# Cross-attention and FP4 feed-forward on eight cores: keys loaded as stacks instead of bounced through HBM, fp32 products instead of split ones, constant products only at the start

## The chip, the cores and the metric

The program runs on all 8 cores of one Trainium2 chip. Each core takes 4 of the 32 batches and shares nothing with the others; the weights are loaded by every core. The time is the device time of the slowest core in microseconds, lower is better.

## The reference

```python
x = x + relu(softmax(q k^T + mask) v @ wo_w.T + wo_b)   # q = layernorm(x), k = v = ctx, 16 heads of 16
x = x + fp4(silu(xn @ fp4(w_gate).T) * (xn @ fp4(w_up).T)) @ fp4(w_down).T   # xn = fp4(layernorm(x))

def fp4(t):                       # blocks of 16 along the last dimension
    scale = max(max|t| / 6, 1e-12)
    return nearest of {0, .5, 1, 1.5, 2, 3, 4, 6} to |t| / scale, with sign, * scale
```

x is 32 x 100 x 256, ctx 32 x 361 x 256, the inner width 704, everything fp32. The mask is all zeros here, and the kernel branches on that once.

## The kernel before

Each core works on batches 0 to 3 in four stages that overlap: loads and the split of keys and queries; a maximum over the keys for each of 16 heads; scores, exponentials and attention; the feed-forward part in 8 units (a batch and one half of the inner width). The order of all work on every engine is a list written out by hand; an engine takes its list strictly from the top, and the five lists meet at semaphores.

**Scores.** fp32 precision comes from fp16 pairs. `high_keys` (ScalarE, L511) rounds a batch's keys to fp16, `low_keys` (GpSimd, L381) subtracts to get the rest. TensorE wants them three to a stack of 96 rows (high, low, high) for each pair of heads, and the cores' partitions can't be rearranged in place: `spill_keys` and `spill_queries` (SyncE, L246) write both parts to HBM, `stack_keys` and `stack_queries` (L249) read them back onto the rows of `key_stack` and `query_stack`. For batch 0 the maxima come straight from the high parts (L1211), for batches 1 to 3 from the stacks (L1206). `max_scores` rotates over 3 banks of PSUM, and `read_max` (VectorE, L759) reduces each one. `scores` (L1237) makes two products into one of 2 banks, `exponentials` (ScalarE, L546) reads it. `attend` (L1133), `sum_rows` (L1089), `turn_reciprocals` (L1100) and `project` (L1110) finish a batch.

**Weights.** Each of three matrices is brought to the FP4 grid (maxima L784 and grid L802 on VectorE; ratio L385, rounding L404 and products with the scale L418 on GpSimd; three passes L558, L561, L563 on ScalarE), as a high and a low part of type fp32r, whose products take one pass. `turn_weights` (L1081) transposes both parts in 8 pieces for each matrix, and `w_copy` (L568) copies each to SBUF.

**Feed-forward.** A product is three fp32r products (`split_product`, L1141). `gate_up` makes 12 of 352 columns for a unit, `down` 9 of 256.

**Constant products.** `fill_turn_bank` (L1045) multiplies a tile of ones: 30 times before batch 1's maxima, 20 times ahead of the first `attend`, once ahead of each of the 24 pieces of weights; `max_scores` has one more (L1204) ahead of each product of batches 1 and 2. Nobody reads them.

```python
if b in (1, 2):
    nc.tensor.matmul(dst, ones[:, 0:S], ones[:, 0:L], start=True, stop=True)
```

## Time and profile before

| | us |
|---|---|
| time, median of 3 runs | 139.75 (138.7 to 140.15) |
| time of the profiled execution | 139.19 |
| span of its slowest core, core 5 | 137.1 |
| spans of the eight cores | 133.7 to 137.1 |
| TensorE / VectorE / ScalarE / GpSimd busy in that span | 109.5 / 95.2 / 73.2 / 70.7 |
| time around the span (139.19 - 137.1) | 2.09 |

The span runs from the first to the last instruction of a core. Busy time of TensorE counts the constant products too. PEclk in a row is the clock that TensorE was granted, 1.00 being 2.4 GHz and 0.50 being 1.2 GHz.

### The profile page before, as it was taken

Reading aid. Unit: us, or ns where it says so; the run is one execution under the profiler, and the core shown is the slowest. Engines: PE = TensorE matmul, PEld = TensorE weight load, DVE = VectorE, ACT = ScalarE, POOL = GpSimd, SP = SyncE. Lnnn points to the kernel's source line nnn. Section 1 sums busy time; section 2 is a strip of 40 time slices with the busy share of each in tenths; the row PEclk is TensorE's granted clock in tenths of the full one; section 3 lists DMA queues with packets and bytes.
Section 4 is the critical chain, followed back from the end, with each engine's and each line's share of the span. In section 5 each row is a group of like instructions: output and inputs, shape, how many; then the busy total and the mean of one; then the engine's idle time right before and its main releaser. Section 6 shows DMA issues by size and latency. Waiting matters only on the chain.

```text
span 137.1 us, 2979 instructions; the slowest of 8 cores (133.7 to 137.1 us)
## 1 busy us (share of the span) xinstructions
PE 109.5 (80%) x1127; PEld 81.5 (59%) x1127; DVE 95.2 (69%) x208; ACT 73.2 (53%) x145; POOL 70.7 (52%) x85
## 2 busy tenths in 40 slices
PE   0002548994199999999998999999999989799981
PEld 0001212452067568788775676878888878798881
DVE  2415899930079806696589898358789998999921
ACT  3026809649007706774457899785863356645310
POOL 3030994992004999009672212006958769999400
PEclk9999999999856999999999999999999999999999
DMA  2999689999934997459340000000000000001011
GB/s 57 265 296 322 221 99 234 211 149 216 178 91 67 259 174 271 130 124 191 56 123 5 0 0 5 1 5 0 7 0 0 5 0 5 0 0 33 28 33 35
DMA packets 11999, 13.35 MB, mean 97 GB/s; under 512 B 4104, under 2 KB 10448, under 8 KB 11984
## 3 DMA queue, kind: packets, MB, share of 16 engines
q1 hardware_dynamic: 11984, 13.14, 41.6%
q8 instruction: 10, 0.16, 0.5%
q14 instruction: 5, 0.04, 0.1%
HBM read 10.40 MB, written 2.71 MB: 96 GB/s over the span
## 4 chain that ended last, share of the span: by engine, by line
PE 44%; DMA 21%; DVE 13%; issue 6%; ACT 5%; POOL 5%; SPq 4%; ACTq 0%; POOLq 0%; DVEq 0%
PE psum L1141 9%; DMA key_t<-in_keys_t 7%; DMA query_rows<-q_lo 6%; PE psum L1237 6%; PE psum L1045 5%; PE psum L1204 5%; PE psum L1206 5%; PE psum L1133 5%; DMA key_stack<-key_rows 4%; DMA key_rows<-k_hi 3%; PE psum L1081 3%; PE psum L1110 3%; DVE w_raw L808 2%; PE psum L1089 2%; DVE w_g L814 2%
## 5 line engine op out<-in xcount | busy, mean ns | idle before, releaser
L759 DVE TENSOR_REDUCE neg_max<-psum 100x1 f32<-100x361 f32 x64 | 30.3, 522 | 14.0 <-PE psum L1206 13.8
L546 ACT ACTIVATE probs<-psum 128x400 f32<-128x400 f32 (+1 forms) x48 | 22.8, 507 | 15.2 <-PE psum L1237 15.0
L1045 PE MATMUL psum<-ones 128*128 128x361 f16 x74 | 17.6, 351 | 1.4 <-ACT wd_lo L568 0.8
L418 POOL TENSOR_TENSOR w_part_hi<-w_g,w_top 128x1536 fp32r<-128x1536 f32 (+1 forms) x3 | 8.2, 2738 | 18.1 <-DVE w_g L802 18.1
L1206 PE MATMUL psum<-key_stack,query_stack 96*100 96x361 f16 x48 | 16.7, 355 | 0.4 <-DVE neg_max L759 0.3
L1204 PE MATMUL psum<-ones 128*100 128x361 f16 x32 | 11.9, 373 | 4.9 <-DMA key_stack<-key_rows 4.9
L1237 PE MATMUL psum<-query_stack,key_stack 97*128 97x200 f16 (+1 forms) x96 | 15.0, 258 | 0.4 <-ACT probs L546 0.2
L1045 PEld LDWEIGHTS psum<-ones 128*128 128x128 f16 x74 | 7.8, 108 | 8.1 <-issue 4.6
L1237 PEld LDWEIGHTS psum<-query_stack,key_stack 97*128 97x128 f16 (+1 forms) x96 | 9.0, 113 | 4.3 <-ACT probs L546 1.3
L1141 PE MATMUL psum<-wgu_hi,x_hi 128*100 128x352 f32 x32 | 10.8, 338 | 0.0
L1211 PE MATMUL psum<-k_hi,q_hi 32*100 32x361 f16 x16 | 7.3, 531 | 4.3 <-DVE neg_max L759 2.5
L1133 PE MATMUL psum<-probs,val_ones 128*17 128x100 f32 (+1 forms) x384 | 10.6, 251 | 0.0
L1141 PE MATMUL psum<-wgu_lo,x_hi 128*100 128x352 f32 x32 | 10.3, 323 | 0.0
L1141 PE MATMUL psum<-wgu_hi,x_lo 128*100 128x352 f32 x32 | 10.3, 323 | 0.0
L1052 PE MATMUL psum<-ident,mask_sum 100*1 100x100 f32 x1 | 0.3, 322 | 11.2 <-ACT w_g L597 11.2
L385 POOL TENSOR_TENSOR w_raw<-w_raw,w_inv 128x1536 f32<-128x1536 f32 (+1 forms) x3 | 8.2, 2732 | 1.7 <-DVE w_inv L788 1.7
L426 POOL TENSOR_TENSOR x_ratio<-x_val,x_inv 100x256 f32<-100x256 f32 x4 | 2.5, 622 | 12.5 <-DVE x_inv L834 12.5
L1204 PEld LDWEIGHTS psum<-ones 128*100 128x100 f16 x32 | 4.5, 142 | 6.9 <-DMA key_stack<-key_rows 5.3
L1133 PEld LDWEIGHTS psum<-probs,val_ones 128*17 128x17 f32 (+1 forms) x384 | 7.8, 97 | 1.5 <-issue 0.6
L418 POOL TENSOR_TENSOR w_part_lo<-w_g,w_scale 128x1536 fp32r<-128x1536 f32 (+1 forms) x3 | 8.2, 2736 | 0.0
L1206 PEld LDWEIGHTS psum<-key_stack,query_stack 96*100 96x100 f16 x48 | 6.6, 138 | 2.2 <-DVE neg_max L759 1.0
L435 POOL TENSOR_TENSOR w_g<-w_g,h_scale 100x352 f32<-100x352 f32 x8 | 6.5, 811 | 2.7 <-DVE w_g L814 2.7
(110 smaller groups left out, 278.5 us busy)
## 6 DMA issues: line engine op xcount, KB each, us to landing
key_stack<-key_rows SPq DMA_DIRECT2D x12, 180.5 KB, 5.7
val_ones<-in_values SPq DMA_DIRECT2D x4, 408.0 KB, 4.1
key_t<-in_keys_t SPq DMA_DIRECT2D x4, 361.0 KB, 10.0
query_stack<-query_rows SPq DMA_DIRECT2D x12, 100.0 KB, 4.7
w_raw<-in_w_gate SPq DMA_DIRECT2D x1, 768.0 KB, 9.9
w_raw<-in_w_up SPq DMA_DIRECT2D x1, 768.0 KB, 11.9
key_rows<-k_hi SPq DMA_DIRECT2D x4, 180.5 KB, 5.6
key_rows<-k_lo SPq DMA_DIRECT2D x4, 180.5 KB, 7.1
```

Of the source, the lines that this page charges most:

```text
L385: nc.gpsimd.tensor_tensor(by_block(w_raw[i][:, :]), by_block(w_raw[i][:, :]), per_block(w_inv[i][:, :], P, w_n[i]), ALU.mult).then_inc(s[" ...
L418: nc.gpsimd.tensor_tensor(by_block(w_part[k][:, 0:w_n[i]]), by_block(w_g[i][:, :]), per_block((w_top, w_low)[k][i][:, :], P, w_n[i]), ALU. ...
L435: nc.gpsimd.tensor_tensor(by_block(deq[k][i][:, :]), by_block(grid[k][i][:, :]), per_block(scale[k][i][:, :], S, widths[k]), ALU.mult).the ...
L546: nc.scalar.activation(probs[kt][0:rows, j, :, :].rearrange("p g q -> p (g q)"), psum[0:rows, SCORE + n % 2, 0:GS * S], ACT.Exp).then_inc( ...
L759: nc.vector.tensor_reduce(neg_max[b % 2][:, h:h + 1], psum[0:S, MAXB + (H * b + h) % MAX_BANKS, 0:L], AX.X, ALU.max, negate=True).then_inc ...
L1045: nc.tensor.matmul(psum[:, TURN, 0:cols], ones[:, 0:P], ones[:, 0:cols], start=True, stop=True)
L1133: last = nc.tensor.matmul(att_bank[PAIR * j:PAIR * j + VW, g * S:(g + 1) * S], val_ones[b][0:rows, kt, h * VW:(h + 1) * VW], probs[kt][0:r ...
L1141: product = nc.tensor.matmul(dst, lhs(l, k), rhs(r, k), start=(first and i == 0), stop=(last and i == len(terms) - 1))
L1204: nc.tensor.matmul(dst, ones[:, 0:S], ones[:, 0:L], start=True, stop=True)
L1206: last = nc.tensor.matmul(dst, query_stack[0:SPLIT_ROWS, b % STACKS, a, c, :], key_stack[0:SPLIT_ROWS, b % STACKS, a, :], start=True, stop ...
L1211: last = nc.tensor.matmul(dst, q_hi[0][rows, half, c, :], k_hi[0][rows, half, :], start=True, stop=not masked)
L1237: last = nc.tensor.matmul(dst, key_stack[0:used, b % STACKS, a, n0:n0 + rows], query_stack[0:used, b % STACKS, a, :, :].rearrange("p c q - ...
```

## The change

Seven things change together.

1. The host lays the keys out as stacks of 96 rows (three copies in fp32), and SyncE loads them in two halves for each batch into `key_3`. `high_keys` rounds all 96 rows straight into `key_stack`; `low_keys` subtracts on rows 0 to 31 alone, 7 halves on GpSimd and the first on VectorE. There are no spills and no stack reads. Queries: `high_queries` and `low_queries` fill `q_parts`, TensorE turns its three parts with fp16 products, `mask_queries` copies them from PSUM into `query_stack`.
2. x and the mask are loaded in shares of 96 and 4 rows, and batch 0 of x comes first by itself.
3. Weights, x and h keep one fp32 part. The products of `gate_product`, `up_product` and `down` are plain fp32 ones (4 of 352 columns for a unit, 3 of 256). `turn_weights` has 4 pieces for each matrix. `low_x` and `low_h` are gone.
4. ScalarE's three passes for the weights become one (`w_abs`), and VectorE takes the maximum (`w_magic`).
5. Silu becomes a Tanh on ScalarE and one more product on VectorE (`gated`).
6. The maxima have 2 banks of PSUM instead of 3; the exponentials' results have 6 buffers instead of 3; gate and up products have more banks.
7. The constant products are 20 at the start, ahead of `turn_queries(0, 0)`. All others are gone.

```diff
-            def spill(src, dst, done):
-                sp.dma_start(dst, src).then_inc(done, 16)
-            def stack_keys(b, part):
-                slot_free(b)
-                sp.wait_ge(k_spilled[b][part], 16)
-                for r in ((0, 2), (1,))[part]:
-                    stack(key_rows[b][part], key_stack[:, b % STACKS], r, k_stacked[b])
+            def load_keys(b, k):
+                if b >= KEY_SLOTS:
+                    sp.wait_ge(k_low[b - KEY_SLOTS][k], 1)
+                pairs = slice(k * JS, (k + 1) * JS)
+                sp.dma_start(key_3[b % KEY_SLOTS][0:ROWS3, pairs, :], keys_t[b][:, pairs, :]).then_inc(key_loaded[b][k], 16)
...
-                nc.gpsimd.tensor_tensor(k_lo[b % 2][:, :, :], key_t[b][:, :, :], k_hi[b % 2][:, :, :], ALU.subtract).then_inc(s["k_low"], 1)
+                low = key_stack[0:PAIR, b % STACKS, pairs, :]
+                nc.gpsimd.tensor_tensor(low, key_3[b % KEY_SLOTS][0:PAIR, pairs, :], low, ALU.subtract).then_inc(k_low[b][k], 1)
...
-                nc.scalar.copy(k_hi[b % 2][:, :, :], key_t[b][:, :, :]).then_inc(s["k_high"], 1)
+                nc.scalar.copy(key_stack[0:ROWS3, b % STACKS, pairs, :], key_3[b % KEY_SLOTS][0:ROWS3, pairs, :]).then_inc(s["k_high"], 1)
...
+                for c in range(2):
+                    nc.scalar.activation(query_stack[0:ROWS3, b % STACKS, k * JS:(k + 1) * JS, c, :], q_turn.rearrange("p (a q) -> p a q", a=JS),
+                                         ACT.Copy, scale=head_mask[0:ROWS3, c:c + 1]).then_inc(s["q_masked"], 1)
...
-                nc.scalar.activation(w_g[i][:, :], w_g[i][:, :], ACT.Relu, bias=minus_least[:, :]).then_inc(s["w_above"], 1)
-                nc.scalar.activation(w_g[i][:, :], w_g[i][:, :], ACT.Identity, bias=least[:, :]).then_inc(s["w_magic"], 1)
+            def w_magic(i):
+                dve.wait_ge(s["w_abs"], i + 1)
+                nc.vector.tensor_scalar(w_g[i][:, :], w_g[i][:, :], LEAST, None, ALU.max).then_inc(s["w_magic"], 1)
...
-                terms = [(l, r, k) for k in steps for l, r in ((0, 0), (0, 1), (1, 0))]
-                for i, (l, r, k) in enumerate(terms):
-                    product = nc.tensor.matmul(dst, lhs(l, k), rhs(r, k), start=(first and i == 0), stop=(last and i == len(terms) - 1))
+            def half_product(dst, u, c0):
+                b, part = divmod(u, PARTS)
+                cols = slice(c0 + part * PART, c0 + (part + 1) * PART)
+                for k in range(HALVES):
+                    last = nc.tensor.matmul(dst[u], x_t[b % slots["x"]][:, k, :], wgu[:, k, cols], start=(k == 0), stop=(k == HALVES - 1))
...
-                    if b in (1, 2):
-                        nc.tensor.matmul(dst, ones[:, 0:S], ones[:, 0:L], start=True, stop=True)
...
-                fill_turn_bank(30)
...
+            pe.wait_ge(s["cleared"], 4)
+            fill(20)
+            turn_queries(0, 0)
```

On TensorE, from the branch on the mask to batch 0's first scores, before (names: `k_hi` and `q_hi` are the high parts of batch 0, `ones` the constant products):

```order
L1438 COMPARE_AND_BRANCH
L1211 MATMUL psum<-k_hi,q_hi 100x361 x2
L1060 MATMUL psum<-ident,q_norm 128x100 x2
L1211 MATMUL psum<-k_hi,q_hi 100x361 x2
L1060 MATMUL psum<-ident,q_norm 128x100 x2
L1211 MATMUL psum<-k_hi,q_hi 100x361 x12
L1045 MATMUL psum<-ones 128x361 x30
L1204 MATMUL psum<-ones 100x361
L1206 MATMUL psum<-key_stack,query_stack 100x361
```

and the same stretch of the changed kernel:

```order
L1296 COMPARE_AND_BRANCH
L1081 MATMUL psum<-key_stack,query_stack 100x361 x14
L959 MATMUL psum<-ident,q_parts 96x100 x4
L1081 MATMUL psum<-key_stack,query_stack 100x361 x2
L959 MATMUL psum<-ident,q_parts 96x100 x4
L1081 MATMUL psum<-key_stack,query_stack 100x361 x2
L966 MATMUL psum<-ident,neg_max 16x100
L1081 MATMUL psum<-key_stack,query_stack 100x361 x2
L959 MATMUL psum<-ident,q_parts 96x100 x4
L1081 MATMUL psum<-key_stack,query_stack 100x361 x3
L959 MATMUL psum<-ident,q_parts 96x100 x4
L1081 MATMUL psum<-key_stack,query_stack 100x361 x9
```

The constant products between batch 0's and batch 1's maxima are gone, and 32 maxima follow one another with only turned queries and one turned maximum (L966) between them. Batch 0's scores (L1104) come behind all of batch 1's maxima; before, they came after 6 of them.

On GpSimd, from batch 0's low key half to the first product with the weights' scale, in the changed kernel:

```order
L309 TENSOR_TENSOR key_stack<-key_0,key_stack 32x1444
L328 TENSOR_SCALAR w_scale<-w_scale 128x96
L319 TENSOR_TENSOR w_raw<-w_raw,w_inv 128x1536
L314 TENSOR_TENSOR q_parts<-q_norm,q_parts 100x8x32 x2
L309 TENSOR_TENSOR key_stack<-key_1,key_stack 32x1444 x2
L309 TENSOR_TENSOR key_stack<-key_0,key_stack 32x1444
L324 TENSOR_TENSOR w_raw<-w_raw,w_g 128x1536
L309 TENSOR_TENSOR key_stack<-key_0,key_stack 32x1444
L333 TENSOR_TENSOR w_raw<-w_g,w_scale 128x1536
```

and on VectorE over about the same time, from batch 0's last maxima to the grid of the first weights (L683 reads a maximum, L712 and L714 are `invert_of`, L725 is `w_magic`):

```order
L683 TENSOR_REDUCE neg_max<-psum 100x1 x10
L707 TENSOR_REDUCE w_scale<-w_raw 128x96
L683 TENSOR_REDUCE neg_max<-psum 100x1 x2
L712 TENSOR_SCALAR w_inv<-w_scale 128x96
L714 RECIPROCAL w_inv<-w_inv 128x96
L725 TENSOR_SCALAR w_g<-w_g 128x1536
L683 TENSOR_REDUCE neg_max<-psum 100x1 x2
L688 TENSOR_SCALAR neg_max_t<-psum 16x100
L683 TENSOR_REDUCE neg_max<-psum 100x1 x16
L729 TENSOR_TENSOR w_g<-w_g,w_raw 128x1536
```

Five of the eight long operations of GpSimd here (L309, L319, L324, L333) are key subtractions on 1444 columns, where before there were two on 722 in this stretch, and VectorE's two short operations and one long one on the weights (L712, L725) now stand in the row between batch 0's and batch 1's maxima.

## Rows read from the trace of the kernel before

**Rows 1.** Busy time of each engine in four stages of core 5.

```profile
core 5: us, PE busy (x) PEld busy (x) DVE busy (x) ACT busy (x) POOL busy (x), PEclk, DMA share, GB/s
0.00:25.74 25.74, 9.11 (x24) 3.28 (x24) 16.69 (x40) 11.67 (x15) 12.46 (x21) 1.00 0.83 212
25.74:41.30 15.56, 10.68 (x46) 6.09 (x46) 5.83 (x12) 6.07 (x6) 5.80 (x4) 0.84 0.93 167
41.30:96.71 55.41, 54.57 (x736) 40.79 (x737) 40.25 (x83) 36.66 (x82) 25.88 (x19) 0.98 0.36 87
96.71:137.10 40.39, 35.11 (x331) 31.37 (x330) 32.43 (x76) 18.78 (x43) 26.58 (x43) 1.00 0.05 13
```

**Rows 2.** The chain that ended last: start us, us, what.

```profile
3.17 9.62 DMA key_t<-in_keys_t
...
22.18 7.74 DMA query_rows<-q_lo
...
31.17 6.08 DMA key_stack<-key_rows
...
50.50 0.81 PE psum L1133 x32
...
62.26 0.63 PE psum L1089 x8
...
63.89 0.82 PE psum L1100 x32
...
66.10 1.73 PE psum L1110 x8
...
94.44 1.93 PE psum L1141 x12
...
131.87 2.37 PE psum L1141 x18
```

**Rows 3.** Groups by line and shape: busy us, mean ns, idle before.

```profile
L759 DVE TENSOR_REDUCE neg_max<-psum 100x1 f32<-100x361 f32 x64 | 30.3, 522 | 14.0 <-PE psum L1206 13.8
L1045 PE MATMUL psum<-ones 128*128 128x361 f16 x74 | 17.6, 351 | 1.4 <-ACT wd_lo L568 0.8 <-ACT wd_hi L568 0.5
...
L1204 PE MATMUL psum<-ones 128*100 128x361 f16 x32 | 11.9, 373 | 4.9 <-DMA key_stack<-key_rows 4.9
...
L381 POOL TENSOR_TENSOR k_lo<-key_t,k_hi 128x722 f16<-128x722 f32 x4 | 6.2, 1560 | 0.0
...
L784 DVE TENSOR_REDUCE w_scale<-w_raw 128x96 f32<-128x1536 f32 x2 | 3.5, 1734 | 0.0
...
L511 ACT CAST k_hi<-key_t 128x722 f16<-128x722 f32 x4 | 3.2, 794 | 1.7 <-DMA key_t<-in_keys_t 1.2 <-PE psum L1211 0.5
L561 ACT ACTIVATE w_g<-w_g,minus_least 128x1536 f32<-128x1536 f32 x2 | 3.2, 1577 | 0.1
...
L568 ACT CAST wgu_hi<-psum 128x512 fp32r<-128x512 f32 x4 | 2.4, 592 | 1.6 <-PE psum L1081 1.5
```

**Rows 4.** Timeline, GpSimd and VectorE, near 15 us and 98 us.

```profile
14.83 3.06 POOL L381 TENSOR_TENSOR k_lo<-key_t,k_hi 128x722 f16<-128x722 f32 x2
...
15.61 0.83 DVE L789 TENSOR_SCALAR w_top<-w_scale 128x96 int32<-128x96 int32 x1
...
97.91 2.59 POOL L418 TENSOR_TENSOR w_part_lo<-w_g,w_scale 128x1408 fp32r<-128x1408 f32 x1
97.98 2.54 DVE L739 SCALAR_TENSOR_TENSOR f_shift<-f_moment,f_rstd 100x1 f32<-100x1 f32 x1 [0.71 <-POOL f_rstd L368]
```

**Rows 5.** Timeline of TensorE: constant products, and what came after the gap.

```profile
20.59 2.74 PE L1211 MATMUL psum<-k_hi,q_hi 32*100 32x361 f16 x6 [1.12 <-DVE neg_max L759]
...
25.74 6.67 PE L1045 MATMUL psum<-ones 128*128 128x361 f16 x30
37.30 0.54 PE L1204 MATMUL psum<-ones 128*100 128x361 f16 x1 [4.88 <-DMA key_stack<-key_rows]
...
43.64 0.32 PE L1206 MATMUL psum<-key_stack,query_stack 96*100 96x361 f16 x1
```

More of the change, by code:

```diff
@@ L1290, in attend_and_feed @@
[L1290 to L1303 removed]
+                for h in range(0, 2):
+                    max_scores(2, h)
@@ new lines, in attend_and_feed @@
+                turn_max(1, after=("queries", 5))
+                scores(0, 2)
+                max_scores(2, 2)
+                scores(0, 3)
+                max_scores(2, 3)
+                scores(0, 4)
+                attend(0, 0)
+                for n in range(5, 7):
+                    scores(0, n)
+                max_scores(2, 4)
+                scores(0, 7)
+                max_scores(2, 5)
+                for n in range(8, 10):
+                    scores(0, n)
+                attend(0, 1)
@@ L1315, in attend_and_feed @@
+                project(0, after=("reciprocals", 0))
+                for h in range(14, 16):
+                    max_scores(2, h)
                 for n in range(4, 6):
                     scores(1, n)
-                max_scores(2, 12)
-                turn_reciprocals(0, after=("weights", 7))
+                attend(1, 0)
+                turn_weights(0, 1, after=("projection", 0))
+                max_scores(3, 0)
+                turn_max(2, after=("queries", 7))
+                max_scores(3, 1)
@@ L1364, in attend_and_feed @@
-                turn_x(0, after=("maxima", 2))
-                attend(2, 0)
-                max_scores(3, 15)
-                turn_weights(1, 4, after=("projection", 1))
+                for h in range(9, 11):
+                    max_scores(3, h)
+                for n in range(4, 6):
+                    scores(2, n)
+                turn_weights(1, 0, after=("weights", 3))
+                max_scores(3, 11)
+                scores(2, 6)
+                max_scores(3, 12)
+                attend(2, 0)
@@ L1368, in attend_and_feed @@
+                max_scores(3, 13)
+                turn_weights(1, 1, after=("weights", 4))
+                max_scores(3, 14)
+                for n in range(7, 9):
+                    scores(2, n)
+                max_scores(3, 15)
+                turn_weights(1, 2, after=("weights", 5))
+                scores(2, 9)
+                attend(2, 1)
+                turn_max(3, after=("maxima", 2))
+                turn_reciprocals(1, after=("weights", 6))
                 for n in range(10, 12):
@@ L1480 @@
     out = nc.dram_tensor("out", (B, S, D), F32, kind="ExternalOutput").ap()
[L1482 to L1484 removed]
+    xattn_ffn(nc, *args, out)
     r = run_bass_kernel_spmd(nc, maps, core_ids=list(range(CORES)))
```

1202 lines of the change are left out of this document (535 added, 667 removed).

## The prediction, made before the changed kernel ran

> **What bounds the kernel now.** I read the stages first, then the chain of waits, then the groups by line, and last two stretches of the timeline. The stages [rows 1] show three different bounds. Up to 25.74 us TensorE is busy for 9.11 us and VectorE for 16.69. From 25.74 to 41.30 nobody is: TensorE has 10.68 of 15.56 us, most of it constant products, VectorE 5.83. The chain [rows 2] says what that stage waits for: the low query part goes out to HBM (7.74 us) and a key stack comes back (6.08 us), and TensorE's row at 37.30 has 4.88 us of idle time before it [rows 5]. From 41.30 to 96.71 TensorE is busy for 54.57 of 55.41 us: it is the bound of the attention stage. From 96.71 to the end TensorE has 35.11 and VectorE 32.43 of 40.39 us, so both run near the bound. The sum below has the same pieces: start of batch 0's scores (41.3 us), attention (55.4), final part (40.4), and the 2.1 us around the span; 41.3 + 55.4 + 40.4 + 2.1 = 139.2, the profiled execution's own time. The median of the runs shown is 139.75, 0.6 above it; my time is on the profiled scale.
>
> **Opening: start of batch 0's scores.** The stack reads go, with the 15.56 us stage in which they were waited for. What is late next is VectorE, which now reads 32 maxima ahead of the first scores instead of 22. When can it begin? The first keys took from 3.17 to 12.79 us with about 2.2 MB of loads (x, mask, gate weights, keys) in front and in them [rows 2]. In the change 1.23 MB are in front and in the first key half, so by the same rate it lands near 7.5 us; 12.8 at worst, if position in the queue buys nothing. Then ScalarE casts 1444 columns, 1.4 us by 794 ns for 722 [rows 3] less some 0.2 fixed, behind the mask sum and two copies of queries of about 0.5 each, and VectorE subtracts 1444 columns, 1.7 us by the row of 1536 columns [rows 3]. The first maximum can then be read near 12.5 to 13.5 us. On VectorE follow 32 reads of 0.47 (30.3 us / 64 [rows 3]), 15.1; two maxima of weights, 3.5 [rows 3]; two inversions of 0.9 and small ones, 2.4; `w_magic`, between nothing and 1.73 by L784 (same shape), I take 1.3. Together 22.3 us, so 35.3 us.
>
> To this comes something that the diff doesn't show. A VectorE operation with two operands in SBUF, or a scalar one from and to SBUF, doesn't run beside a GpSimd operation: the 96 columns of `w_top` took 0.83 us and ended at 16.44, when the first of the two key subtractions ended, and one column of `f_shift` took 2.54 us under the 2.59 us of L418, ending with it [rows 4]. Reads of maxima have their operand in PSUM and don't wait. GpSimd's key subtractions are 4 of 1560 ns for 722 columns [rows 3]; in the change seven of 1444 columns, about 3.1 us each by the same row, though they cover only 32 rows. Three of them lie in its row just when VectorE wants to invert the second weights' scales and take `w_magic`, both of the kind that waits. Each wait is between 0 and 3.1 us; I take 2.5 for each of two, 5 us. Batch 0's scores then start near **40 us** (35 without the waits). So the opening gives only 1 us, though batch 1's maxima are all done by then and 10 of them are no longer in the next stage.
>
> A rule of the Trainium skill bears on this (GPSIMD Engine Reference, Specifications): GpSimd's way into SBUF is shared with VectorE, and they contend when a VectorE instruction runs in a two-port mode or reads two SBUF operands. The rows above agree. Another (VectorE: DVE Perf Modes, Mode 2x_2P) says that an fp32 tensor-scalar from SBUF yields two results a cycle, by which `w_magic` would be an estimated 0.8 us instead of my 1.3; no row here has one of that size.
>
> **Attention.** TensorE's list in this stage loses: 10 maxima of batch 1 with their constants (the twenty took 0.15 us each at full clock, 3.0), 16 more constants of batch 2 (2.4), 16 single ones and one run of 20 (3.24 us in the chain for the 20 of them, 0.16 each; 5.8 together, bounded from above by L1045's mean busy share of 0.24), half of the 16 pieces of weights (2.1, less 0.9 because an fp32 transpose takes longer), and the first unit's 12 products, 1.93 [rows 2]. That is 14.3 of its 54.57 us: about 40 us remain, of which 36 by counting (32 maxima 4.8, scores 8.6, attend 11 x 0.81, sums 3 x 0.63, reciprocals 3 x 0.82, projections 3 x 1.73 [rows 2], weights 2.5, the rest 1.5). VectorE had 40.25 [rows 1]; 10 reads (4.7), the low queries and x (1.1) and a rounding (1.6) go, one maximum of weights (1.6) and two `w_magic` (2.6, between 0 and 3.4) come: 37. With more waits behind GpSimd, whose long operations fill some 28 us of this stage and which some 12 operations of VectorE can meet (0 to 13 us, I take 6, half of what even odds give), 43. ScalarE had 36.66; four copies of queries and two casts of keys (+3.3), one pass more and two fewer over the weights (-1.5, 1577 ns each), 8 copies fewer (-3.6), 35. So VectorE becomes the bound, with 43 us, and I add 5 us of waits, as before's TensorE had by the same count (55.4 against about 50.6). **48 us**, 7.4 less than before.
>
> **Final part.** Here the change costs time. A projection is 4 plain fp32 products of 256 columns and shows 8 entries in 1.73 us, 0.43 for a product; 12 fp32r products of 352 columns take 1.93, 0.16 each [rows 2]. By columns a plain product of 352 is 0.595 us, so a unit's gate and up products are 4 x 0.595 = 2.38 instead of 1.93, and `down` is 3 x 0.43 = 1.30 for a unit instead of 1.18 (18 in 2.37). On TensorE, from the last scores: seven units +0.45 each (+3.1), the first unit, which was made before the last scores and now comes after them (+2.4), 8 x 0.12 (+1.0), 8 constants (-1.3), 4 pieces of weights (-1.1): 35.1 + 4.1 = 39.2. VectorE gets `gated` (8 x 0.49) and a scalar operation for each unit (1.4) and loses `low_h` (3.6) and `low_x` (1.1): 33. So TensorE is the bound, at 39.2, plus its waits, 5.3 before, of which 2 go because the last unit no longer needs a high and a low copy in turn: **42.5 us**, 2.1 more than before. Silu to Tanh saves a table load of 1.3 us on ScalarE, which has room (18.78 busy).
>
> Sum: 40 + 48 + 42.5 + 2.1 = 132.6, say **132.5 us**, 5% below the profiled execution. Bounds of the unknown prices: -5 (no waits in the opening) and -5 in attention; +4 (late keys), +5 in attention.
>
> **Rivals.** *(a) GpSimd doesn't hold VectorE up.* Then the scores start at 35 and attention takes 43 (40 us of TensorE's or 37 of VectorE's work, plus waits): 35 + 43 + 42.5 + 2.1 = 122.6. Against it are the two rows of the timeline [rows 4]; for it, that in the queue's order many of VectorE's operations wait for GpSimd's result anyway, and then meet it idle.
>
> *(b) The clock, and slower than before.* The constant products kept TensorE at 2.4 GHz. In the row at 20.59 products of 361 columns followed one another in step with VectorE's reads, six in 2.74 us; the 30 constant products after them took 6.67 us, 0.222 each, against 0.162 for the 20 in the later run, so they began at the lower clock [rows 5]. After the idle 4.88 us the clock was at 1.2 GHz (0.54 us a product) and back by 43.64 (0.32), in dense work. Now batches 0 and 1 are maxima alone, 0.15 us of product for every 0.47 of read, and TensorE's share in attention is 36 of 48 us. If it stands at 1.2 GHz through half of attention, TensorE needs 36 x 1.5 = 54, plus 3 to 5 of waits 58: 40 + 58 + 42.5 + 2.1 = 142.6. It decides from about 55 us in attention, that is, from 40% of it at the lower clock. Against: work back to back brought the clock up again each time, and at 1.2 GHz attention is back to back; the final part is 39 of 42.5 us dense.
>
> The Trainium skill speaks for this rival: TensorE: Matmul & The Clock Gate (What's actually happening) has the lower clock as the default, released by activity, and its Part 4 says that transposes don't count as such. By that, the pieces of weights and turned h would no longer be covered by constants. No row here separates transposes from the products around them.
>
> *(c) The opening is as late as before or later*, since 10 MB of loads instead of 7 stand in the queue and the keys land near 12.8: 44 + 48 + 42.5 + 2.1 = 136.6.
>
> **Chances.** The forecast (127 to 136): 0.48. (a), 119 to 127: 0.23. (b), 138 to 148: 0.16. (c), 135 to 139: 0.13. The range from 120 to 141 leaves out the lower edge of (a) and the upper half of (b). Faster by over 1% (below 138.35) holds the forecast, (a), most of (c) and little of (b): 0.79. Slower by over 1% (above 141.15) is two thirds of (b): 0.12, and 0.09 is left between. A measurement of this kernel can tell about 1% from no change.
>
> **What would show it.** Batch 0's first scores near 40 us (35 for (a), 44 for (c)); VectorE's L712, L725 and L664 lasting far longer than their columns, and ending with a GpSimd operation; VectorE's busy time near 43 of 48 us in attention; from the last scores to the end 42.5 us with TensorE busy for 39; PEclk at 1.00 except shortly after the opening. I would be wrong if the plain fp32 products are not as costly in the final part as a projection, if VectorE has idle time of more than 5 us in attention, or if PEclk stays near 0.5 for tens of microseconds.

## The result, and the profile after

The changed kernel takes 147.04 us (median, 146.62 to 148.81), beside 139.95 (138.7 to 140.38) for the kernel before on the same chip: a ratio of 1.057, 95% interval 1.041 to 1.073. It is about 6% slower where 5% faster was forecast. Executions that are slowed on one die are left out of all ratios, and where a run below has no ratio, too few of the others were left (the profiled executions of c_all, silu_back, b_no_max_const and order_tail were slowed ones).

The profiled execution took 146.62 us, with a span of 144.7 on core 6. The rows that answer to [rows 1], columns as there:

```profile
core 6: us, PE busy (x) PEld busy (x) DVE busy (x) ACT busy (x) POOL busy (x), PEclk, DMA share, GB/s
0.00:25.74 25.74, 13.43 (x49) 6.11 (x49) 14.71 (x35) 15.15 (x19) 12.75 (x20) 0.73 0.91 232
25.74:42.10 16.36, 9.59 (x31) 3.77 (x32) 15.36 (x22) 7.59 (x13) 12.70 (x5) 0.50 0.61 172
42.10:98.60 56.50, 52.39 (x663) 38.64 (x662) 37.84 (x68) 34.63 (x74) 32.07 (x22) 0.76 0.08 23
98.60:144.70 46.10, 38.98 (x234) 25.22 (x232) 34.19 (x82) 15.71 (x38) 21.94 (x35) 1.00 0.04 11
```

The opening ends at 42.1 us (forecast 40), attention takes 56.5 (48), the final part 46.1 (42.5). The column to read is PEclk: 0.50 late in the opening and 0.76 in attention, where the kernel before had 0.84 and 0.98. Only the final part is at full clock. The first rows are not to be compared by this column: the 1.00 of the kernel before up to 25.74 us [rows 1] stands where its trace has no record of the clock (on core 5 the first is at 29.6 us). Its own products say otherwise:

```profile
L1211 PE MATMUL psum<-k_hi,q_hi 32*100 32x361 f16 x16 | 7.3, 531 | 4.3 <-DVE neg_max L759 2.5
```

Batch 0's maxima took 0.53 us for 361 columns, against 0.32 at 43.64 [rows 5]. So the kernel before ran the start of its opening at 1.2 GHz too. What differs is that its 30 constant products brought the clock up near 30 us. In the change the 20 at the start bring it up near 5 us, and it is lost again at 9 to 12 us, while TensorE waits for queries and the mask (three gaps of 1.68 to 1.92 us on core 6). It stays down until 46 us at least. The page's second part, 40 slices of 3.6 us each, shows where:

```profile
PE   6711558605899999995999959999899998975992
...
DVE  4008998999879958898266795116786999999411
...
POOL 3110889997272994886921453724262667576400
PEclk9996555555555799996559995569999999999999
```

TensorE stands at 1.2 GHz from about 12 to 49 us, comes up, and falls twice more. Both later falls come in a slice in which TensorE's own digit is 5, or right behind one. While the clock is down in attention TensorE reads 9, busy because it is slow, and VectorE reads 1 to 6. The cores differ here:

```profile
core 2: 138.8 us, clock 0.862
...
core 6: 144.7 us, clock 0.800
```

All eight stand at 0.50 from 15 to 45 us. All eight come up between 46 and 50 us, so the first 5 to 7 us of attention are at the low level everywhere. Behind that six of them fall to 0.50 twice; cores 2 and 4 do not, and their attention takes 49.8 us, near the forecast. The slowest core sets the time. So two things are to be explained: the clock, and the final part, which takes 46.4 to 46.5 us on the seven cores that never lost it there.

In step with the falls stand VectorE's operations held behind GpSimd. VectorE and GpSimd on core 6 (start us, us, engine, line):

```profile
30.59 2.92 DVE L725 TENSOR_SCALAR w_g<-w_g 128x1536 f32<-128x1536 f32 x1
...
61.79 2.92 POOL L309 TENSOR_TENSOR key_stack<-key,key_stack 32x1444 f16<-32x1444 f32 x1
62.37 3.96 DVE L729 TENSOR_TENSOR w_g<-w_g,w_raw 128x1536 f32<-128x1536 f32 x1
...
82.19 3.17 POOL L324 TENSOR_TENSOR w_raw<-w_raw,w_g 128x1408 f32<-128x1408 f32 x1 [2.16 <-DVE w_g L725]
82.25 3.39 DVE L735 SCALAR_TENSOR_TENSOR x_ratio<-x_grid,x_ratio 100x256 f32<-100x256 f32 x1
```

`w_grid(1)` (L729) and `x_ratio` (L735) begin inside a GpSimd operation and end 1.62 and 0.29 us after it, about what they last alone (1.75 and 0.4 us), like the two rows of [rows 4]. And TensorE around the first of them:

```profile
62.49 0.36 PE L1081 MATMUL psum<-key_stack,query_stack 96*100 96x361 f16 x1
...
66.83 0.54 PE L1081 MATMUL psum<-key_stack,query_stack 96*100 96x361 f16 x1 [1.90 <-DVE neg_max L683]
67.16 0.54 PE L1104 MATMUL psum<-query_stack,key_stack 97*128 97x200 f16 x2
```

The next read of a maximum stood behind `w_grid(1)` in VectorE's queue, so TensorE got no bank and sat idle for 1.90 us. Ahead of that gap a maximum shows 0.36 us, behind it 0.54: 2.4 GHz and 1.2 GHz, as at 37.30 in [rows 5]. On core 6 the work at the lower clock lasts to about 77 us. All eight cores have this gap, of 1.89 to 1.91 us, and a second one of 1.58 us behind `x_ratio`; on the six that fall, the clock falls 1 to 4 us after a gap begins. Whether a third bank for the maxima, as before the change, would have bridged the gaps was not tested.

### The profile page after: what moved, and what is told of

Read it like the earlier page. It is cut to its first block, busy times and chain, and to the rows that moved or that the text cites. A ratio compares the mean times of both kernels' runs of the same rounds, so it can differ in the third digit from the quotient of the medians.

```text
span 144.7 us, 2612 instructions; the slowest of 8 cores (138.8 to 144.7 us)
## 1 busy us (share of the span) xinstructions
PE 114.4 (79%) x973; PEld 73.7 (51%) x973; DVE 102.1 (71%) x204; ACT 73.1 (50%) x142; POOL 79.5 (55%) x80
## 4 chain that ended last, share of the span: by engine, by line
PE 42%; DVE 35%; DMA 8%; issue 5%; ACT 4%; SPq 2%; POOL 1%; DVEq 0%; POOLq 0%; ACTq 0%
PE psum L1081 9%; DMA w_raw<-in_w_gate 8%; PE psum L1104 7%; DVE neg_max L683 6%; PE psum L1024 6%; PE psum L1002 4%; PE psum L1067 4%; PE psum L1033 4%; DVE w_raw L735 3%; DVE x_ratio L735 3%; PE psum L982 3%; DVE w_g L729 3%; DVE w_g L740 2%; DVE w_scale L707 2%; DVE h_scale L747 2%
## 5 line engine op out<-in xcount | busy, mean ns | idle before, releaser
L683 DVE TENSOR_REDUCE neg_max<-psum 100x1 f32<-100x361 f32 x64 | 31.8, 527 | 8.8 <-PE psum L1081 7.6
L1081 PE MATMUL psum<-key_stack,query_stack 96*100 96x361 f16 x64 | 27.6, 474 | 12.7 <-DVE neg_max L683 10.6
L481 ACT ACTIVATE probs<-psum 128x400 f32<-128x400 f32 (+1 forms) x48 | 22.3, 506 | 18.9 <-PE psum L1104 18.5
L1033 PE MATMUL psum<-wgu,x_t 128*100 128x352 f32 x64 | 20.9, 462 | 1.3 <-DVE w_raw L754 0.7
L309 POOL TENSOR_TENSOR key_stack<-key,key_stack 32x1444 f16<-32x1444 f32 x7 | 20.3, 2912 | 2.8 <-ACT key_stack L436 2.8
L1104 PE MATMUL psum<-query_stack,key_stack 97*128 97x200 f16 (+1 forms) x96 | 17.7, 308 | 0.0
L1033 PEld LDWEIGHTS psum<-wgu,x_t 128*100 128x100 f32 x64 | 10.0, 166 | 7.8 <-ACT x_t L510 1.1
L1104 PEld LDWEIGHTS psum<-query_stack,key_stack 97*128 97x128 f16 (+1 forms) x96 | 10.8, 132 | 5.1 <-issue 1.8
L1067 PE MATMUL psum<-wd,key 128*100 128x256 f32 (+1 forms) x48 | 11.4, 382 | 2.2 <-DVE y_out L766 2.2
L324 POOL TENSOR_TENSOR w_raw<-w_raw,w_g 128x1536 f32<-128x1536 f32 (+1 forms) x3 | 10.0, 3347 | 5.5 <-DVE w_g L725 5.5
L436 ACT CAST key_stack<-key 96x1444 f16<-96x1444 f32 x8 | 11.2, 1396 | 3.4 <-DMA key<-in_keys_t 3.4
L333 POOL TENSOR_TENSOR w_raw<-w_g,w_scale 128x1536 f32<-128x1536 f32 (+1 forms) x3 | 8.2, 2734 | 7.2 <-DVE w_g L729 7.2
L467 ACT ACTIVATE query_stack<-psum,head_mask 96x400 f16<-96x400 f32 x16 | 8.6, 591 | 3.3 <-PE psum L959 3.3
L1002 PE MATMUL psum<-wo_t,att_raw 128*100 128x256 f32 x32 | 8.4, 407 | 0.3 <-DVE att_raw L696 0.3
L319 POOL TENSOR_TENSOR w_raw<-w_raw,w_inv 128x1536 f32<-128x1536 f32 (+1 forms) x3 | 8.2, 2733 | 0.3 <-DVE w_inv L714 0.2
```

What stands on the lines that cost most here:

```text
L309: nc.gpsimd.tensor_tensor(low, key_3[b % KEY_SLOTS][0:PAIR, pairs, :], low, ALU.subtract).then_inc(k_low[b][k], 1)
L324: nc.gpsimd.tensor_tensor(w_raw[i][:, :], w_raw[i][:, :], w_g[i][:, :], ALU.add).then_inc(s["w_rounded"], 1)
L436: nc.scalar.copy(key_stack[0:ROWS3, b % STACKS, pairs, :], key_3[b % KEY_SLOTS][0:ROWS3, pairs, :]).then_inc(s["k_high"], 1)
L481: nc.scalar.activation(probs[(KT * b + kt) % PROBS][0:rows, j, :, :].rearrange("p g q -> p (g q)"), psum[0:rows, SCORE + n % SCORE_BANKS, ...
L683: nc.vector.tensor_reduce(neg_max[b % 2][:, h:h + 1], psum[0:S, MAXB + (H * b + h) % MAX_BANKS, 0:L], AX.X, ALU.max, negate=True).then_inc ...
L1002: last = nc.tensor.matmul(proj_bank, att[b][:, g, :], wo_t[:, g, :], start=(g == 0), stop=(g == GS - 1))
```

## The experiments

Two theories were put against one another. **T1:** the change leaves out constant products, and wherever TensorE only keeps pace with VectorE's reads the clock falls for want of them. **T2:** VectorE is held behind GpSimd, TensorE idles behind that, and the idle stretches lose the clock. Behind these come runs on the final part. Stage lengths are given by core (first of batch 0's scores; from there to the start of the last scores; from there to the end), since the slowest core's time also depends on how many cores lose the clock in that execution. By this measure core 6 of the change has 56.3 and 46.4 us; its row above runs to the end of the last scores. The runs were made on several chips, so their ratios to the kernel before on the same chip compare better than their times (the change: 1.057).

### Constants put back: c_open, c_late, c_all

```diff
 def max_scores(b, h):
+    if b in (0, 1):          # c_open; (2, 3) in c_late; (0, 1, 2, 3) in c_all
+        fill(1)
     if H * b + h >= MAX_BANKS:
```

> The change, with one constant product (128 rows, 361 columns, into the bank that nothing uses yet) ahead of every max product of batches 0 and 1 and nothing else; nothing is left out of the computation. Theory T1, the clock is lost where TensorE waits in step with VectorE's reads and nothing fills the waits: PEclk in the opening stays at 1.00 from 14 to 42 us instead of 0.50, 32 reads take 0.47 us each instead of 0.585 (3.7 us less), the first scores start near 38 instead of 42.1, and attention, whose work is not touched, still loses its clock near 67 to 76 and 86 to 95 us on most cores: about 143. Rival T2, the low clock follows from stretches of idle time behind held VectorE operations and constants of 0.15 us don't matter: still 0.50 in the opening, first scores at 42 to 43, 147 in all.

> The change, with the same constant product ahead of every max product of batches 2 and 3 only; nothing is left out of the computation. T1: the opening is unchanged (0.50 from 14 to 47 us, scores at 42), the clock in attention stays at 1.00 on more cores than the two of eight in the change, attention takes 50 us instead of 53.5 to 56.4 on the slowest core, 142 in all. T2: the falls come at the long idle stretches (a weights' grid held for 3.96 us, x_ratio for 3.39 us) whatever fills the other waits; 146 to 147.

> The change, with the constant product ahead of every max product of all four batches; nothing is left out of the computation. T1: both gains together, first scores near 38, attention 49 to 50, final part 46: 135 to 137, below the kernel before. T2: 146 to 147, the clock rows as in the change.

Measured: c_open 146.18 us (ratio to the kernel before 1.040, 1.027 to 1.054), c_late 144.78 (1.031, 1.020 to 1.042), c_all 143.97 (1.018, 1.007 to 1.029).

In c_open the clock is no longer flat, but the first scores start at 40.5 to 42.9 us, as late as in the change. Windows of core 6:

```profile
15.00:25.00 10.00, 8.33 (x28) 3.19 (x26) 8.95 (x18) 6.14 (x8) 9.34 (x8) 0.50 1.03 260
25.00:30.00 5.00, 2.89 (x18) 1.46 (x16) 4.93 (x6) 3.89 (x7) 5.00 (x3) 0.84 1.00 227
30.00:40.00 10.00, 6.49 (x28) 3.33 (x28) 8.76 (x14) 4.31 (x8) 6.25 (x2) 0.51 0.35 114
```

The low clock was there before the first maximum. At it a constant takes 0.3 us and the maximum behind it 0.3, so the pair costs the 0.6 us that a read then takes. The clock rose only between 22 and 27 us and was lost again near 30, where TensorE idles twice (on core 7 for 1.40 us up to 29.62, the fall is at 29.8, and for 3.36 us behind `w_magic(0)`). So this run does not show an opening at full clock. It bounds it, though: from the first read of a maximum to the first scores VectorE is busy for 24.95 of 27.01 us in the change (core 6), so a faster TensorE could win 2.1 us there at most. T1's 3.7 us were wrong: VectorE, in part held, sets the opening. Core 7 also kept the clock from 40 us to the end of attention and took 47.9 us for it, 1.9 less than cores 2 and 4 of the change, which came up near 49 us.

In c_late all eight cores keep full clock from 50 to 80 us, so constants do cover the stretch at 62. Behind `x_ratio` seven of eight still fall (core 5, 85 to 90: 0.50), and attention takes 50.8 to 54.6. T1 holds in part: constants are a partial remedy, worth some 3 us in c_all by the medians and 5 by the ratios. What makes the gaps is the next question.

### Shorter key subtractions: low_quarter

```diff
 def low_keys(b, k):          # GpSimd's
-    pairs = slice(k * JS, (k + 1) * JS)
+    pairs = slice(k * JS, k * JS + 1)
```

> The change with GpSimd's seven subtractions of keys cut to one pair of heads out of four (361 of 1444 columns each, about 0.75 instead of 2.91 us); three quarters of the low key parts of these halves are left out of the computation. T1, the clock falls for want of constants: opening still at 0.50, the two waits of VectorE behind these subtractions go (about 3 us in the opening), scores near 39, attention still loses the clock near x_ratio's wait: 142 to 144. T2, the clock falls at the idle stretches that the holding makes: the clock stays up in attention on most cores, attention 46 to 48, total 135 to 138.

Measured: 138.43 us (0.984, 0.972 to 0.997), though it holds no constant more than the change. GpSimd's seven rows go from 2912 to 910 ns:

```profile
L309 POOL TENSOR_TENSOR key_stack<-key,key_stack 32x361 f16<-32x361 f32 x7 | 6.3, 910 | 6.4 <-ACT key_stack L436 6.4
```

On core 6 the opening's two held operations become these (1.88 and 2.92 us in the change):

```profile
27.85 0.20 DVE L712 TENSOR_SCALAR w_inv<-w_scale 128x96 f32<-128x96 f32 x1
...
28.76 1.31 DVE L725 TENSOR_SCALAR w_g<-w_g 128x1536 f32<-128x1536 f32 x1
```

The first scores start at 37.5 to 39.9 us instead of 41.1 to 42.6, with the clock still at 0.50. So the holding cost the opening about 3.3 us. In attention no core falls at 60 to 75; all eight do near 80, behind `x_ratio`, which waits for another GpSimd operation (L324). So T2 has both parts right, at 8.6 us below the change. But this run also takes work off GpSimd, three quarters of seven low key halves; the next runs keep all of it.

### The same work in another order: hold_order, hold_23, hold_2, hold_const

In outline, by engine:

```diff
 GpSimd:   low_keys(3, 0)
+          low_keys(3, 1)             # place 2; its cast moved up on ScalarE
           w_round(1)
-          low_keys(3, 1)
 VectorE:  w_magic(2)
+          middle(1)                  # place 3
           round_of("x", 0)
           grid_of("x", 0)
-          middle(1)
           reciprocal_sums(2)
-          w_grid(2)
           f_shifts(1)
+          w_grid(2)
```

hold_23 has places 2 and 3, hold_2 only place 2. hold_order has both and place 1: `w_invert(1)` and `w_magic(0)` behind twelve of batch 1's reads. hold_const is hold_order with c_all's constants. Nothing is left out of the computation in any.

> The change with the same work in another order at three places, no constants: VectorE inverts the second weights' scales and takes w_magic(0) behind twelve of batch 1's reads instead of ahead of them (three key subtractions stand on GpSimd there); GpSimd does the last key subtraction ahead of w_round(1), with its cast moved up on ScalarE, so that w_grid(1) meets an idle GpSimd; and VectorE takes x_mid of batch 1 ahead of x_ratio of batch 0 and f_shift(1) ahead of w_grid(2). T2, VectorE held behind GpSimd is the cost, and its idle stretches lose the clock: first scores 3 to 3.5 us earlier (38.5 to 39), w_grid(1) 1.6 instead of 3.96 us, f_shift(1) 0.2 instead of 3.1, attention 46 to 48 us, most cores at full clock in it: 136 to 139. T1, the clock falls for want of constant products however VectorE is ordered: first scores near 39, but six of eight cores still at 0.50 for 10 us or more of attention: 142 to 144.

> The change with only the two places in attention put in another order (the last key subtraction ahead of w_round(1), x_mid of batch 1 ahead of x_ratio of batch 0, f_shift(1) ahead of w_grid(2)); the opening as in the change, no constants. If these two idle stretches of TensorE are what lost the clock in attention: first scores at 42 as in the change, all or nearly all cores at full clock from 60 us on, attention 48 to 49.5, 139 to 141. If the earlier opening of the full reordering was what saved the clock: falls at 65 to 80 again on most cores, 143 to 145.

> The change with only the last key subtraction moved ahead of w_round(1) (and its cast on ScalarE moved up). If the stretch at w_grid(1) alone loses the clock: no fall at 65 to 80 us, none at 80 to 95 either, attention 47 to 49, 140 to 141. If each idle stretch loses it by itself: no fall at 65 to 80, but one at 80 to 95 on most cores, attention 49 to 52, 142 to 144.

> The change with the full reordering and a constant product ahead of every max product of all four batches. If idle stretches were the cause and the low clock left over in the opening (up to 50 us) still costs: clock back by 40 instead of 50, attention 46 to 48, first scores as with the reordering alone, 137 to 139. If constants only add to TensorE's list once the holds are gone: attention 49 to 50, 140 to 142.

Measured: hold_order 140.56 us (1.006, 0.997 to 1.014), hold_23 138.89 (0.990, 0.983 to 0.996), hold_2 142.65 (1.024, 1.015 to 1.033), hold_const 142.55 (1.017, 1.002 to 1.032).

hold_23 decides it: not one constant more, 8 us below the change (0.990 against 1.057), and level with the kernel before. The same places in its trace (core 3):

```profile
63.36 1.75 DVE L729 TENSOR_TENSOR w_g<-w_g,w_raw 128x1536 f32<-128x1536 f32 x1
...
65.25 2.81 POOL L333 TENSOR_TENSOR w_raw<-w_g,w_scale 128x1536 f32<-128x1536 f32 x1 [1.97 <-DVE w_g L729]
...
79.73 1.20 DVE L735 SCALAR_TENSOR_TENSOR x_ratio<-x_grid,x_ratio 100x256 f32<-100x256 f32 x1
```

```profile
65.72 0.32 PE L1081 MATMUL psum<-key_stack,query_stack 96*100 96x361 f16 x1
66.39 0.33 PE L1104 MATMUL psum<-query_stack,key_stack 97*128 97x200 f16 x2 [0.36 <-ACT probs L481]
66.56 0.32 PE L1081 MATMUL psum<-key_stack,query_stack 96*100 96x361 f16 x1
```

```profile
42.10:87.50 45.40, 42.62 (x662) 31.36 (x661) 36.28 (x68) 33.58 (x72) 32.21 (x22) 0.94 0.12 34
```

`w_grid(1)` takes 1.75 us instead of 3.96, the idle 1.90 us is gone, and the maximum behind it shows 0.32. On all eight cores the clock is full from 65 us to the last scores. Three of them have attention at 45.3 to 45.4 us; the other five, which lose the clock once between 54 and 63, at 48.3 to 48.5. (The three lose it once in the final part, which takes them 48.1 to 48.2 us.) So of core 6's 56.3 us the holding itself is about 4.4 (49.8 on the two cores of the change that kept the clock, less 45.4) and the clock that it loses 6.5.

The loss between 54 and 63 us has a gap of its own, which the reordering made. The cast that was moved up on ScalarE now stands ahead of `w_copy`, for which TensorE waits. Core 0 (the other seven have the same gap of 1.11 us, and on five of the eight the clock falls within 1.1 us of its start; the change has no gap there):

```profile
54.03 1.41 ACT L436 CAST key_stack<-key 96x1444 f16<-96x1444 f32 x1
...
56.06 1.06 PE L992 MATMUL psum<-ident,att_rec 100*32 100x100 f32 x20 [1.11 <-ACT wgu L497]
```

Neither VectorE nor GpSimd has a part in this one. So what goes with the fall is TensorE's idle time, whichever engine makes it, and it costs these five cores 3 us.

hold_2 says whether one place is enough. Windows of its core 4, in which TensorE's busy time is the second number and the clock the last but two:

```profile
65.00:70.00 5.00, 4.64 (x71) 3.74 (x67) 3.59 (x9) 3.60 (x9) 4.76 (x5) 1.00 0.00 0
...
80.00:85.00 5.00, 3.51 (x38) 2.93 (x42) 3.35 (x7) 2.04 (x6) 1.61 (x4) 0.66 0.00 0
85.00:90.00 5.00, 5.00 (x86) 3.86 (x78) 1.70 (x6) 2.51 (x6) 2.95 (x3) 0.50 0.01 3
```

No core falls at 65 to 80, all eight do behind `x_ratio`, where the gap of 1.58 us is still there: each gap can lose the clock by itself. Six cores take 51.5 to 51.7 us for attention, 2 to 5 below the change's six; taking the second gap away too is worth another 3 to 6.

hold_order gains 1 to 4 us in the opening (first scores 38.4 to 41.0) and gives them back: `w_magic(0)` later makes `w_round(0)` later, and `w_grid(0)` then meets the fourth key subtraction, 4.46 us instead of 1.75. Attention is 48.1 to 50.9. A hold that is moved isn't gone. hold_const is 2 us slower than hold_order by the medians, but the intervals of the ratios overlap. Its attention takes 49.2 to 50.5 us although its clock comes up earlier: with these gaps closed, constants gain nothing that the runs can tell.

### Constants taken from the kernel before: b_no_max_const

```diff
-                    if b in (1, 2):
-                        nc.tensor.matmul(dst, ones[:, 0:S], ones[:, 0:L], start=True, stop=True)
```

> The kernel before without the constant product ahead of each of the 32 maxima of batches 1 and 2; its runs of 30 and 20 and the single ones stay. T1, constants between the waits keep the clock: PEclk falls to 0.50 in attention on most cores, which costs 4 us or more net of the 4.7 us of constants left out: 141 to 146. T2, the clock falls only at long idle stretches, which the kernel before doesn't have in attention: clock as before, TensorE's list 4.7 us shorter, 136 to 139.

Measured: 140.85 us beside 141.09, with no ratio. Seven of eight cores are at full clock from 50 us on, and attention takes them 52.6 to 54.9 us instead of 54.5 to 56.2. So T1 is wrong for the kernel before on these seven: their attention keeps the clock without these constants. TensorE is busy for 9.7 to 10.0 of 10 us from 80 to 90, and its longest gap behind 50 us is 1.24. Core 1 had a longer one and took 58.8 us:

```profile
51.79 0.36 PE L1204 MATMUL psum<-key_stack,query_stack 96*100 96x361 f16 x1 [2.00 <-DMA key_stack<-key_rows]
```

It waited 2.00 us for a key stack from HBM; at 53.3 us its clock fell, for 10 us. Here too it is idle time that goes with the fall, this time made by a transfer. Whether the constants would have covered this gap stays open.

### The final part: one_pass, down2, silu_back

one_pass declares `wgu` and `x_t` as fp32r. The other two edits:

```diff
-DOWN_BANKS = (3, 3, 3, 3)
+DOWN_BANKS = (3, 0, 3, 0)           # down2; a down product waits for the bank's last y_out
-nc.scalar.activation(tanh[...], gate[u], ACT.Tanh, scale=0.5)
+nc.scalar.activation(silu[...], gate[u], ACT.Silu)       # silu_back; gated(0) to gated(7) go
```

> The change with the weights and x of the gate and up products held as fp32r, so that each product goes in one pass instead of four; what the second and third pass of a split product would add in precision is left out of the computation. Prices the plain fp32 products: a pair of gate products 0.3 instead of 1.20 us, 32 products 14 us less of TensorE's time. If TensorE's fp32 products are the bound of the final part, it takes 40 us or less instead of 46.4 (total 140.5 or less). If VectorE is (34.2 of 46.1 us busy, 4.6 to 5.0 of 5 in the middle), it takes 43 to 45: 143.5 to 146.

> The change with the output products of batches 1 and 3 in PSUM bank 0 instead of all four in bank 3, so that a batch's first down product doesn't wait until VectorE has added the one before. One theory of the final part's 46.4 us (42.5 forecast): the one bank puts y_out in line with the products, 2.2 us of TensorE's waits at the end; then the final part takes 44 to 44.5 and the whole 144.5 to 145. The other: the end hangs on the last h's round, turn and copy, and TensorE catches up anyway: 146 to 147.

> The change with one part of it undone: ScalarE makes Silu in one pass again, as in the kernel before, instead of Tanh with VectorE's gated behind it (8 operations of 0.51 us less on VectorE, a table load of 1.28 more on ScalarE). Theory: VectorE, not TensorE's plain fp32 products, bounds the final part: it takes 42 to 43 us instead of 46.4, 143 in all. Rival: the tail (down products behind one another in one bank) sets the end, and the 4 us on VectorE are gained only in part: final part 45 to 46, 146 in all.

Measured: one_pass 146.71 us (1.042, 1.027 to 1.057), final part 45.3 to 46.9 us on seven cores and 49.1 on one; down2 145.21 (1.030, 1.018 to 1.043), final part 45.2 to 45.3 instead of 46.4 on all eight. silu_back 146.62 without a ratio, final part 44.3 to 44.5 us on the six cores at full clock. The windows of the final part, one_pass (core 4) and silu_back (core 0):

```profile
97.50:142.70 45.20, 33.13 (x201) 23.68 (x200) 33.63 (x81) 15.17 (x38) 21.91 (x35) 0.81 0.04 11
```

```profile
90.50:134.80 44.30, 39.01 (x237) 25.43 (x235) 30.56 (x74) 17.14 (x40) 22.12 (x35) 1.00 0.04 11
```

A quarter of the passes for the gate and up products and still 45 us: with less to do TensorE falls to 0.81 of its clock and is still busy for 33.13. Four us less on VectorE (34.3 to 30.56) give 2.1, with TensorE's 39.01 unchanged. So VectorE leads the middle of this part. What the passes cost at full clock is not shown, since no core of one_pass kept it (0.79 to 0.92 in the final part). The rest is the end of it, TensorE on core 6 of the change:

```profile
132.38 2.81 PE L1067 MATMUL psum<-wd,key 128*100 128x256 f32 x12 [1.49 <-DVE y_out L766]
135.03 0.42 PE L1056 MATMUL psum<-ident,w_g 100*128 100x100 f32 x3
135.80 2.81 PE L1067 MATMUL psum<-wd,key 128*100 128x256 f32 x12 [0.35 <-DVE y_out L766]
138.45 0.42 PE L1056 MATMUL psum<-ident,w_g 100*128 100x100 f32 x3
139.22 2.81 PE L1067 MATMUL psum<-wd,key 128*100 128x256 f32 x12 [0.35 <-DVE y_out L766]
```

Three batches' down products stand behind VectorE's last work, though those of batches 1 and 2 need nothing from it but a free bank.

### Put together: best2, order_tail, order_tail_silu, all_order_silu

```diff
 TensorE:  down(1, 1)
+          down(2, 0, after=("down", 0))
+          down(2, 1)
           turn_h(6, after=("inner", 4))
-          down(2, 0, after=("down", 1))
-          down(2, 1)
           turn_h(7, after=("inner", 5))
```

All four have this and the two banks. order_tail adds hold_23; order_tail_silu adds silu_back to that; all_order_silu adds place 1, with `w_grid(0)` behind four of batch 2's reads. best2 is hold_const with that same `w_grid(0)`.

> The reordering and the constants as in the run before, and with them w_grid(0) behind four reads of batch 2 (it met the fourth key subtraction, 4.46 us instead of 1.75), two output banks, and the down products of batch 2 ahead of turned h of the last two units. Expected from the rows: 2 us less in attention or the opening from w_grid(0), 1.1 from the banks, 1 to 1.7 from the order of the down products: 133 to 136, below the kernel before. If the end hangs on the last h's chain instead, 136 to 138.

> The two reorderings in attention (138.9 by themselves), two output banks, and the down products of batch 2 ahead of turned h of the last two units; no constants. Final part 44.1 instead of 46.4 as where the same two edits stood with constants, attention 45 to 48.5 as with the reorderings: 136 to 137. If TensorE without constants loses its clock in the final part through it, 138 to 139.

> The run before with Silu on ScalarE in one pass. If the VectorE work and the tail are separate costs, the gains add: 44.1 less 2.1 is 42, 134 to 135. If both are the same waiting seen from two sides, the final part stays at 43.5 to 44: 136 to 137.

> The run before with the opening's order too (w_invert(1) and w_magic(0) behind twelve of batch 1's reads, w_grid(0) behind four of batch 2's). First scores at 38.5 to 41 instead of 42; if what is moved doesn't come back in attention as it did in the full reordering (w_grid(0) 4.46 us behind the fourth key subtraction), 132 to 133.5; if it does, 134 to 136.

Measured: best2 137.47 us (0.988, 0.977 to 0.999), order_tail 136.64 (0.972, 0.956 to 0.988), order_tail_silu 134.87 (0.963, 0.953 to 0.974), all_order_silu 137.07 (134.75 to 139.26, no ratio). The final part is 44.0 to 44.2 us in the first two and 42.3 to 42.5 in the others, so the gains of the tail (2.3) and of Silu (1.7 here, 2.1 alone) nearly add. order_tail_silu, with the change's own key layout and no added constant, is the fastest version, below both kernels. Seven of its cores keep the clock behind the gap of 1.11 us, one doesn't (47.0 us of attention instead of 45.3 to 45.5). Its core 3, and the tail of its TensorE:

```profile
0.00:42.90 42.90, 24.28 (x79) 10.26 (x80) 30.16 (x56) 22.90 (x31) 25.45 (x24) 0.62 0.76 198
42.90:88.20 45.30, 42.58 (x661) 31.35 (x660) 35.93 (x68) 33.59 (x72) 32.09 (x22) 0.94 0.12 34
88.20:130.60 42.40, 38.51 (x237) 25.41 (x235) 30.46 (x74) 17.12 (x40) 22.39 (x36) 0.99 0.04 12
```

```profile
118.84 5.36 PE L1059 MATMUL psum<-wd,key 128*100 128x256 f32 x24
124.04 0.69 PE L1048 MATMUL psum<-ident,w_g 100*128 100x100 f32 x6
124.96 2.84 PE L1059 MATMUL psum<-wd,key 128*100 128x256 f32 x12 [0.23 <-ACT key L523]
```

In all_order_silu the first scores come at 38.3 to 41.8 us, but attention takes 48.1 to 50.1: on core 2 `w_grid(0)` is held to 3.01 us and `w_magic(1)` to 2.58, so what the opening gains comes back again.

## Why the prediction was wrong, by its own steps

The forecast was 132.5 us, the profiled execution took 146.6: +2.1 in the opening, +8.5 in attention, +3.6 in the final part, -0.2 around the span. The clock lost in attention is 6.5 of these 14 us. Without it the sum would be near 140, still above the range of 127 to 136 (the two cores that kept it have spans of 138.8 and 139.4 us). The rest is the final part (3.6), the opening (2.1) and 2.0 more of attention.

- **Opening, 40 us: 42.1, the right size from partly wrong terms.** The first maximum was read at 15.06 us, not 12.5 to 13.5, since VectorE, in queue order, waited 6.8 us for the second x load (11.39) ahead of its key subtraction. From there 27.0 us passed, against 22.3 + 5. The holding of VectorE was real, but 3.6 us and not 5 (L712 1.88 instead of 0.20, L725 2.92 instead of 0.9 to 1.0). The work without the waits was 21.3 us (24.95 busy less 3.6), the two waits were 3.6, and 2.1 us came in which VectorE was idle, most of them between its reads: at 1.2 GHz these followed one another every 0.585 us late in the opening instead of 0.47.
- **`w_magic` 1.3 us: alone it takes 0.89 (1408 columns) to 0.95.** The estimate from the Trainium skill (VectorE: DVE Perf Modes, Mode 2x_2P), 0.8 us, was nearer than my price from the row of 1536 columns.
- **Key subtractions of 3.1 us: 2.91,** right.
- **Attention, 48 us: the step that failed.** Its sum stood on TensorE at full clock. On cores 2 and 4, which kept it from 49 us on, attention took 49.8 us, with VectorE busy for 41.8 (43 forecast) and TensorE for 43.8 (36 to 40; 6.65 of it at half the clock); on core 6 it took 56.3. The step had 6 us of VectorE's waits behind GpSimd and 5 us of further waits in it, and took both as lost time only. It didn't follow one through to the other: a hold of 2 to 3 us on VectorE is an idle gap of 1.6 to 1.9 us on TensorE, and behind it TensorE runs for 3 to 10 us at half its clock. hold_23 shows both sizes, 4.4 us by the holds and 6.5 by the clock. The 4.4 us are near the 6 that the step had; the clock it had at nothing, having put it into rival (b).
- **Rival (b), with 0.16, gave 142.6 us, and was the kind of result that came.** What it named, the clock in attention, is what set the end. Its reason, maxima without constants between them, is only partly so: constants alone (c_late) leave 50.7 to 54.6 us of attention, another order without them 45.3 to 48.5. And its number holds a compensation: it had 58 us for attention, 1.5 more than came, and the opening and the final part came 5.7 later. The point that spoke against it, that dense work brings the clock up, was true (on core 6 it is up again near 77 us) and not enough, since the next gap came at 85.
- **Rival (a), no holding,** is refuted by low_quarter and the rows. **Rival (c), late keys,** was right by 2 us in the start of the reads and no more.
- **Final part, 42.5 us: 46.1.** TensorE's work was forecast at 39.2 and is 38.98; VectorE's at 33 and is 34.2. The waits were mis-sized, 7.1 us instead of 3.3. I called TensorE the bound because its sum was the larger, but the order of the waits decides: VectorE leads until its last grid at 135 us, and then TensorE has down products of three batches left. `gated` on VectorE costs 1.7 to 2.1, the single bank and the late down products 2.3. The fp32 passes, which I named as the cost, lie for the most part in time in which TensorE would otherwise wait: one_pass gains 1.2 us at most, at a lower clock.

The sign that I had written down for being wrong, PEclk near 0.5 for tens of microseconds, is what the trace shows.

## What to carry to other kernels

Where a slow engine can hold a fast one up, follow the hold through to TensorE: the gap costs its own length, and if the clock falls there, about twice that again in the work behind it (6.5 us for gaps of 1.90 and 1.58 us). Change the order so that two-operand VectorE work meets an idle GpSimd, and put TensorE's leftover work ahead of its last waits, before adding constant products; and follow the moved operation too, since its hold may only move with it, or make a new gap on another engine as the cast did. The engine with the larger sum of busy time need not be the bound (38.98 against 34.19 us in the final part): take work from each in turn and see what the stage gives back.

## What the runs showed of the hardware

- A VectorE operation held behind GpSimd ends about its own length after GpSimd's: `w_grid(1)`, 1.75 us alone, took 3.96 us under an L309 row that ends 1.62 us before it. Held were TENSOR_TENSOR, SCALAR_TENSOR_TENSOR with both operands in SBUF, even of 100x1 (3.12 us on core 2, 0.15 on core 6), and TENSOR_SCALAR from and to SBUF. Not held were reads from PSUM, `x_mid` with one operand in PSUM (0.42 us inside a GpSimd operation of 3.45), BN_STATS, RECIPROCAL and TENSOR_REDUCE of one SBUF operand (1.74 us for 1536 columns inside L309). This is narrower than [rows 4] let me say. The trace agrees with the rule of the Trainium skill (GPSIMD Engine Reference, Specifications) that two SBUF operands or a two-port mode are what contends.
- Behind an idle gap of 1.90 us in attention products of 0.36 us took 0.54. The same gap went with a fall of the clock on six of eight cores of one execution and not on the other two. Gaps of 1.11 us went with a fall on five of eight cores (hold_23) and one of 2.00 us on the one core that had it (b_no_max_const), while gaps of up to 1.24 us there did not. What tells these apart isn't shown.
- The opening stood at 1.2 GHz in the change and in every version of it without constants, and so did that of the kernel before up to its 30 constant products. It cost 2.1 us at most up to the first scores, and the level left over from it some 1.9 us of attention (core 7 of c_open, 47.9 against 49.8). low_quarter reached its first scores at 37.5 to 39.9 us at the same clock. The Trainium skill (TensorE: Matmul & The Clock Gate, What's actually happening) has that level as the default; here it held from 15 to 45 us on all eight cores.
- GpSimd's subtraction took its time by columns, not rows: 2912 ns for 32x1444, 910 for 32x361, and 1560 for 128x722 in [rows 3].
